# One of a head's 64 row gathers moved from GpSimd to 128 register-addressed transfers on SyncE

## The chip, the cores and the metric

The kernel runs on one core of a Trainium2 chip. The metric is device time in microseconds (us) of one execution, the median of several runs. The engines are TensorE (PE), VectorE (DVE), ScalarE (ACT), GpSimd (POOL) and SyncE (SP).

## What is computed

Four residual layers over x (16 batches, 512 tokens, 128 features): a graph attention, a mixture of 8 experts, a second graph attention, and product-key attention with 8 heads. The change lies in the last:

```python
kv_scores, indices = _pk(x, Wq_pk, pk_keys)          # 16 of 16384 rows per token and head
ind = indices + offsets[None, None, :, None]
k = jnp.einsum('bnhk,bnhkd->bnhd', kv_scores, keys_table[ind])
v = jnp.einsum('bnhk,bnhkd->bnhd', kv_scores, values_table[ind])
sim = jnp.einsum('bihd,bjhd->bhij', q, k)            # causal, softmax over j
out = jnp.einsum('bhij,bjhd->bhid', attn, v)
```

So each token of each head picks 16 rows of a table, and its key and value are sums of these rows, weighted by a softmax. Keys and values lie side by side in `table`: one row is 256 floats, 1 KB.

## The kernel before, in words

There are 16 x 8 = 128 heads H in a row (`HEADS`), each of 4 tiles t (`NT`) of 128 tokens. For each tile VectorE finds the 16 row numbers per token (`find`, last line L936, which writes `row_i`) and adds to `row_ready`. GpSimd (L282 to L293) loops over pairs of heads: per tile it waits for `row_ready`, and for each of two groups of 8 picks it waits for `kv_group` (TensorE has used up what stood in these slots a head ago), then issues 8 indirect transfers at L290. Each fetches one table row for each of the 128 tokens into one of the 64 slots of `rows`. A slot is one pick of one tile, and `row_in` has a semaphore for each group of 8 slots.

TensorE multiplies each slot by a diagonal matrix of the pick's weights (`diag`, written by ScalarE at L620) and sums the 16 products in one bank (`combine`, L423). It waits for `diag_ready` and `row_in` ahead of each 8. After the fourth tile it does the head's attention (`attend`). VectorE and TensorE work ahead: in the turn of head H and tile t, `scores` and `find` make the row numbers of head H+1, tile t, before TensorE combines head H, tile t. The steps of the next batch's first three layers lie between, at fixed places (`UNITS_WITH_STEP`).

SyncE loads the weights and then runs a loop over batches: `load_front(b + 1)` (adjacency at L243 after `adj_used`, x at L246 after `xb_moved`) and `store_y(b)` (L251 after `y_used`, then a wait for `y_out`). The last batch's y is stored tile by tile at L260. `move_stream` on VectorE (L878) waits for `y_out` and, by `xb_moved`, lets x be loaded.

```python
for k in range(GROUP):
    pool.indirect_dma_start(
        rows[:, GROUP * ring + k, :], None, table,
        bass.IndirectOffsetOnAxis(
            ap=row_i[:, par, t, GROUP * g + k:GROUP * g + k + 1], axis=0),
    ).then_inc(row_in[ring], 16)
```

Of the kernel before, what the change touches and what calls it, by code (L numbers as in the profile page):

```python
# [22 lines left out]
U32 = mybir.dt.uint32  # L23
# [3 lines left out]
ds = bass.ds  # L27

P = 128
B, N, D = 16, 512, 128  # L30
NT = N // P
E, HID = 8, 256
HC = HID // P
NH, DK, NKEY = 8, 64, 128
TOPK = 16
NKV = NKEY * NKEY
# [10 lines left out]
GROUP = 8  # L47
GROUPS = TOPK // GROUP
RING = NT * GROUPS
HEADS = B * NH  # L50
HX = D + 2


def program(nc, x, adjT, wgT0, wgT1, wg0, wg1, ac0, ac1, gate_w, gate_b, w1, b1, w2, b2,
            wpkT, keysT, wq, table, wo, out):
    ctx = ExitStack()
    with ctx:
        def sb(name, shape, dt=F32):
            return ctx.enter_context(nc.sbuf_tensor(name, shape, dt))

        def sem(name):
            return ctx.enter_context(nc.semaphore(name))
# [15 lines left out]
        ac_sb = sb("ac_sb", [P, 2, 2])  # L78
        wx = sb("wx", [P, 2, HX])
        wsrc = sb("wsrc", [P, 2, P])  # L80
# [10 lines left out]
        xT = sb("xT", [P, N])  # L91
        hx = sb("hx", [P, NT, HX])
        hid = sb("hid", [P, 4, N])
# [20 lines left out]
        qT = sb("qT", [P, 2, N])  # L114
        kv = sb("kv", [P, 2, NT, 2 * D])
        kT = sb("kT", [P, N])
        rows = sb("rows", [P, RING * GROUP, 2 * D])
        diag = sb("diag", [P, 2, TOPK, P])
        prob = sb("prob", [P, 2, N])
        probT = sb("probT", [P, NT, N])  # L120
# [10 lines left out]
        pick = sb("pick", [P, TOPK, NC])  # L131
        row_f = sb("row_f", [P, TOPK])
        row_i = sb("row_i", [P, 2, NT, TOPK], U32)
# [20 lines left out]
        kv_ps = bank[3]  # L154
# [11 lines left out]
        turn_pool, turn_dve, turn_sp = sem("turn_pool"), sem("turn_dve"), sem("turn_sp")  # L166
# [18 lines left out]
        best_ready, wexp_ready, wgt_ready = sem("best_ready"), sem("wexp_ready"), sem("wgt_ready")  # L185
        row_ready = sem("row_ready")
        row_in = [sem(f"row_in{i}") for i in range(RING)]
        diag_ready, kv_group, kv_copied = sem("diag_ready"), sem("kv_group"), sem("kv_copied")
        kT_ready, kT_copied = sem("kT_ready"), sem("kT_copied")
        s_ready, max_ready, p_ready = sem("s_ready"), sem("max_ready"), sem("p_ready")  # L190
# [35 lines left out]
        def step_of(h, t):  # L226
            return UNITS_WITH_STEP.index((h, t)) if (h, t) in UNITS_WITH_STEP else None


        @block.sync  # L230
        def _(sp):
            sp.sem_inc(y_out, 1)
            sp.dma_start(xb[:, :, :], x_v[:, 0:NT, :]).then_inc(x_in, 16)
            for dst, src in graph_loads:
                sp.dma_start(dst, src).then_inc(graph_weights_in, 16)
            sp.dma_start(adj_sb[:, :, :], adj_v[:, 0:NT, :]).then_inc(adj_in, 16)
            for dst, src in weight_loads:
                sp.dma_start(dst, src).then_inc(weights_in, 16)

            def load_front(f):  # L240
                sp.wait_ge(adj_used, f)
                sp.sem_inc(turn_sp, 1)
                sp.dma_start(adj_sb[:, :, :], adj_v[:, ds(NT * f, NT), :]).then_inc(adj_in, 16)  # L243
                sp.wait_ge(xb_moved, f)
                sp.sem_inc(turn_sp, 1)
                sp.dma_start(xb[:, :, :], x_v[:, ds(NT * f, NT), :]).then_inc(x_in, 16)  # L246

            def store_y(b):
                sp.wait_ge(y_used, NH * (b + 1) + 1)
                sp.sem_inc(turn_sp, 1)  # L250
                sp.dma_start(out_v[:, ds(NT * b, NT), :], yb[:, :, :]).then_inc(y_out, 16)  # L251
                sp.wait_ge(y_out, 16 * (b + 1) + 1)
                sp.sem_inc(turn_sp, 1)

            with sp.Fori(0, B - 1) as b:
                load_front(b + 1)
                store_y(b)
            for t in range(NT):
                sp.wait_ge(y_used, B * NH + t + 1)
                sp.dma_start(out_v[:, NT * (B - 1) + t, :], yb[:, t, :]).then_inc(y_out, 16)  # L260
            sp.wait_ge(y_out, 16 * (B - 1 + NT) + 1)


        @block.gpsimd
        def _(pool):
            pool.memset(ident[:, :], 0.0).then_inc(made, 1)
            pool.memset(causal[:, :], 0.0).then_inc(made, 1)
            pool.wait_ge(made, 2)
            pool.affine_select(out=ident[:, :], in_=ident[:, :], compare_op=ALU.not_equal, fill=1.0,
                               base=0, pattern=[[-1, P]], channel_multiplier=1).then_inc(made, 1)  # L270

            pool.affine_select(out=causal[:, :], in_=causal[:, :], compare_op=ALU.is_ge, fill=CAUSAL_NEG,
                               base=0, pattern=[[-1, P]], channel_multiplier=1).then_inc(made, 1)
            pool.iota(iota_i[:, :], [[1, NC]], base=0, channel_multiplier=0).then_inc(made, 1)
            pool.iota(head_row_i[:, :], [[NKV, NH]], base=0, channel_multiplier=0).then_inc(made, 1)
            pool.wait_ge(made, 6)


            with pool.Fori(0, HEADS // 2) as i:
                for par in range(2):  # L280
                    H = 2 * i + par
                    for t in range(NT):  # L282
                        pool.wait_ge(row_ready, NT * H + t + 1)  # L283
                        for g in range(GROUPS):
                            ring = GROUPS * t + g

                            pool.wait_ge(kv_group, GROUPS * (NT * H + t) + g + 1)  # L287
                            pool.sem_inc(turn_pool, 1)  # L288
                            for k in range(GROUP):
                                pool.indirect_dma_start(  # L290
                                    rows[:, GROUP * ring + k, :], None, table,
                                    bass.IndirectOffsetOnAxis(
                                        ap=row_i[:, par, t, GROUP * g + k:GROUP * g + k + 1], axis=0),  # L293
                                ).then_inc(row_in[ring], 16)
# [3 lines left out]
        def _(pe):  # L298
            mm = nc.tensor.matmul

            pe.wait_ge(graph_weights_in, GRAPH_WEIGHTS)
            for g in range(2):
                last = mm(bank[7][:, 2 * g:2 * g + 2], wgT_sb[g], ac_sb[:, g, :], start=True, stop=True)
# [22 lines left out]
            def project(f, g):  # L326
                pe.wait_ge(xT_ready, 4 * f + 2 * g + 2)
                mm(src_ps[:, :], wsrc[:, g, :], xT[:, :], start=True, stop=True).then_inc(src_ready, 1)
                for t in range(NT):
                    last = mm(hx_ps[t // 2][:, (t % 2) * HX:(t % 2 + 1) * HX], xT[:, t * P:(t + 1) * P],  # L330
                              wx[:, g, :], start=True, stop=True)
                last.then_inc(hx_ready, 1)

            def messages(f, g):
# [3 lines left out]
                for it in range(NT):  # L338
                    for jt in range(NT):
                        last = mm(msg_ps[it // 2][:, (it % 2) * HX:(it % 2) * HX + width],  # L340
                                  att[:, jt, it * P:(it + 1) * P], hx[:, jt, 0:width],
# [69 lines left out]
                mm(sim_ps[:, 0:2 * NKEY], (xT if first else xs)[:, t * P:(t + 1) * P],  # L411
                   pk_w[:, h * 2 * NKEY:(h + 1) * 2 * NKEY], start=True, stop=True).then_inc(sim_ready, 1)

            def combine(H, par, t):

                n = NT * H + t
                pe.wait_ge(kv_copied, n + 1)
                for k in range(TOPK):
                    slot = TOPK * t + k
                    if k % GROUP == 0:  # L420
                        pe.wait_ge(diag_ready, GROUPS * n + k // GROUP + 1)
                        pe.wait_ge(row_in[slot // GROUP], 16 * GROUP * (H + 1))
                    last = mm(kv_ps[:, 0:2 * D], diag[:, t % 2, k, :], rows[:, slot, :],  # L423
                              start=(k == 0), stop=(k == TOPK - 1))
                    if k % GROUP == GROUP - 1:
                        last.then_inc(kv_group, 1)
# [84 lines left out]
            def batch(b, last):  # L511
                for h in range(NH):
                    H = NH * b + h
                    more = not (last and h == NH - 1)
                    if more:
                        query(H + 1, (h + 1) % NH)
                    for t in range(NT):
                        step = None if last else step_of(h, t)
                        if step is not None:
                            early(b + 1, step)  # L520
                        if more:
                            scores(H + 1, (h + 1) % NH, t)
                        combine(H, h % 2, t)
                        if step is not None:
                            late(b + 1, step, t == NT - 1 or step == UP + E)
                        if not more:
                            attend_tile(H, h, h % 2, t)
                    if more:
                        attend(H, h, h % 2)

            with pe.Fori(0, B - 1) as b:
                batch(b, False)
            batch(B - 1, True)


        @block.scalar
        def _(act):
# [12 lines left out]
            def pair_scores(f, g):  # L550

                act.wait_ge(hx_ready, 2 * f + g + 1)
                for q in range(2):
                    last = A(hx[:, 2 * q:2 * q + 2, :].rearrange("p a b -> p (a b)"),
                             hx_ps[q][:, 0:2 * HX], ACT.Copy)
                last.then_inc(hx_copied, 1)
# [132 lines left out]
        def _(dve):  # L689
# [106 lines left out]
            def received(f, g):  # L796
                dve.wait_ge(msg_ready, 2 * f + g + 1)
                msg = [msg_ps[q][:, 0:2 * HX].rearrange("p (a b) -> p a b", b=HX) for q in range(2)]
                if g == 0:
# [271 lines left out]
```

## Time and profile before

| | |
|---|---|
| median of 3 runs | 10426.85 us (10426.74 to 10427.49) |
| the profiled execution's own time | 10425.54 us |
| its span | 10423.4 us |
| GpSimd busy | 7774.2 us, 75% |
| TensorE busy | 7365.8 us, 71% |
| VectorE busy | 5533.4 us, 53% |
| ScalarE busy | 4096.4 us, 39% |
| DMA engines: gathers' queue, SyncE's queue | 36.0%, 0.9% |

The span is what the profile covers; the execution's own time is 2.1 us longer. Busy time doesn't count register and semaphore instructions nor the issue of a transfer, so a "busy" GpSimd is its work on the gathers alone. SPq is SyncE's sequencer. In the timeline the columns are start, duration, engine, line, operation, and in brackets the idle time ahead of it and what ended it.

### The profile page before, as it was taken

To read this page: it belongs to the slowest core of one execution; us is meant where nothing else is said; L and a number is where in the kernel's file an instruction comes from. 1 tells how busy PE (TensorE), PEld (TensorE's weight loads), DVE (VectorE), ACT (ScalarE), POOL (GpSimd) and SP (SyncE) were. 2 spreads that over 40 slices of the span, in tenths; PEclk is the share of its full clock that TensorE was granted. 3 is DMA by queue.
4 is the path that set the end of the run, shared out by engine and by line. 5 is a ranking of instruction groups with operands and counts; after the bars stand their busy time and mean duration, and the time that the engine had idled before them with its cause. 6 is when DMAs were issued, how large, how long until landed. Compare 5 with 4: busy or idle time off the path is not lost.

```text
span 10423.4 us, 113172 instructions
## 1 busy us (share of the span) xinstructions
PE 7365.8 (71%) x29040; PEld 5616.3 (54%) x29040; DVE 5533.4 (53%) x23699; ACT 4096.4 (39%) x12195; POOL 7774.2 (75%) x8202
## 2 busy tenths in 40 slices
PE   6777767777676776767767677676776767767666
PEld 4555555555555555555555555555555555555544
DVE  5555554555555555555555555555555555555543
ACT  3433433344343433434444344343443444334322
POOL 3777777777777777777777777777777777777777
PEclk8888988888888888988888888888888888888888
DMA  2333333333333333333333333333333333333333
GB/s 77 105 105 111 105 111 105 105 112 105 111 106 112 105 105 111 106 111 105 105 112 105 111 105 105 111 106 111 105 105 112 106 111 105 105 111 106 106 105 100
DMA packets 421129, 1111.26 MB, mean 107 GB/s; under 512 B 132627, under 2 KB 149523, under 8 KB 420116
## 3 DMA queue, kind: packets, MB, share of 16 engines
q0 software_dynamic: 393216, 1074.27, 36.0%
q1 hardware_dynamic: 27284, 29.64, 0.9%
q8 instruction: 268, 4.39, 0.2%
q14 instruction: 361, 2.96, 0.1%
HBM read 1099.19 MB, written 4.19 MB: 106 GB/s over the span
## 4 chain that ended last, share of the span: by engine, by line
POOL 72%; issue 24%; PE 2%; POOLq 1%; DVE 1%; ACT 0%; DMA 0%; SPq 0%; DVEq 0%; ACTq 0%
POOL rows L290 72%; PE bank L423 1%; POOLq L287 0%; DMA rows<-table,row_i 0%; PE bank L369 0%; PE bank L436 0%; POOLq L288 0%; PE bank L401 0%; PE bank L359 0%; POOLq L283 0%; PE bank L371 0%; PE bank L340 0%; ACT prob L633 0%; ACT diag L620 0%; DVE nrow L948 0%
## 5 line engine op out<-in xcount | busy, mean ns | idle before, releaser
L290 POOL DMA_INDIRECT rows<-table,row_i x8192 | 7772.9, 949 | 2630.0 <-issue 2624.5
L423 PE MATMUL bank<-rows,diag 128*128 128x256 f32 x16384 | 4602.3, 446 | 1796.8 <-DMA rows<-table,row_i 1752.2
L423 PEld LDWEIGHTS bank<-rows,diag 128*128 128x128 f32 x16384 | 3709.9, 230 | 2645.8 <-issue 1809.2
L620 ACT ACTIVATE diag<-ident,wgt 128x128 f32<-128x128 f32 x8192 | 2441.2, 389 | 3.4 <-DVE wgt L942 3.4
L626 ACT ACTIVATE kv<-bank 128x256 f32<-128x256 f32 x512 | 195.5, 382 | 4777.5 <-PE bank L423 4777.5
L886 DVE MAX8 half<-bank 128x8 f32<-128x128 f32 x1024 | 253.6, 289 | 2395.6 <-PE bank L411 2384.0
L928 DVE TENSOR_TENSOR pick<-bank,pos 128x864 f32<-128x864 f32 x512 | 541.2, 1057 | 17.6
L931 DVE TENSOR_TENSOR pick<-pick,bank 128x864 f32<-128x864 f32 x512 | 539.3, 1053 | 17.7
L934 DVE TENSOR_REDUCE row_f<-pick 128x16 f32<-128x864 f32 x512 | 539.0, 1053 | 17.7
L436 PE MATMUL bank<-kT,qT 128*128 128x128 f32 (+3 forms) x1024 | 406.5, 481 | 160.4 <-DVE kT L960 160.4
L633 ACT ACTIVATE prob<-bank,nrow 128x128 f32<-128x128 f32 (+3 forms) x512 | 269.8, 527 | 607.7 <-DVE nrow L948 607.7
L964 DVE SCALAR_TENSOR_TENSOR yb<-bank,prec,yb 128x128 f32<-128x128 f32 x512 | 144.5, 344 | 673.8 <-issue 673.8
L940 DVE RECIPROCAL wrec<-wsum 128x4 f32<-128x4 f32 x128 | 22.7, 178 | 841.3 <-ACT wexp L611 841.3
L477 PE MATMUL bank<-probT,kv 128*128 128x512 f32 x1016 | 359.3, 502 | 111.1 <-DVE probT L953 111.1
L948 DVE TENSOR_REDUCE nrow<-bank 128x1 f32<-128x128 f32 (+3 forms) x512 | 251.5, 491 | 320.9 <-PE bank L439 320.9
L411 PE MATMUL bank<-pk_w,xs 128*128 128x256 f32 x1016 | 346.8, 425 | 87.9 <-DVE pick L931 86.8
L448 PE MATMUL bank<-ident,prob 128*128 128x128 f32 x1280 | 251.9, 295 | 162.0 <-ACT prob L633 156.5
L477 PEld LDWEIGHTS bank<-probT,kv 128*128 128x128 f32 x1016 | 207.0, 215 | 269.1 <-issue 237.3
L369 PE MATMUL bank<-w_sb,hid 128*128 128x128 f32 x2048 | 351.2, 294 | 0.0
L953 DVE COPY probT<-bank 128x128 f32<-128x128 f32 (+3 forms) x512 | 248.9, 486 | 156.6 <-PE bank L448 144.4
L369 PEld LDWEIGHTS bank<-w_sb,hid 128*128 128x128 f32 x2048 | 277.3, 190 | 100.9 <-issue 53.6
L401 PE MATMUL bank<-xs,wq_sb 128*128 128x512 f32 x256 | 181.0, 796 | 201.5 <-DVE yb L964 153.9
(131 smaller groups left out, 7816.3 us busy)
## 6 DMA issues: line engine op xcount, KB each, us to landing
rows<-table,row_i POOLq DMA_INDIRECT x8192
adj_sb<-adjT SPq DMA_DIRECT2D x16, 1024.0 KB, 5.7
xb<-x_in SPq DMA_DIRECT2D x16, 256.0 KB
out<-yb SPq DMA_DIRECT2D x15, 256.0 KB, 3.0
w_sb<-w SPq DMA_DIRECT2D x2, 1024.0 KB
rows<-wpkT SPq DMA_DIRECT2D x1, 512.0 KB
rows<-keysT SPq DMA_DIRECT2D x1, 512.0 KB
wq_sb<-wq SPq DMA_DIRECT2D x1, 512.0 KB
```

The costliest lines, as they stand in the source:

```text
L290: pool.indirect_dma_start(rows[:, GROUP * ring + k, :], None, table, bass.IndirectOffsetOnAxis(ap=row_i[:, par, t, GROUP * g + k:GROUP * g ...
L369: mm(o, hid[:, (HC * e + c) % 4, t * P:(t + 1) * P], w2_sb[:, e, c, :], start=(c == 0), stop=False)
L411: mm(sim_ps[:, 0:2 * NKEY], (xT if first else xs)[:, t * P:(t + 1) * P], pk_w[:, h * 2 * NKEY:(h + 1) * 2 * NKEY], start=True, stop=True). ...
L423: last = mm(kv_ps[:, 0:2 * D], diag[:, t % 2, k, :], rows[:, slot, :], start=(k == 0), stop=(k == TOPK - 1))
L436: mm(s_ps[it % 2][:, 0:(it + 1) * P], q, kT[:, 0:(it + 1) * P], start=True, stop=False, skip_group_check=True)
L477: last = mm(qoy_ps[:, jt * P:N], kv[:, par, jt, D:2 * D], probT[:, jt, jt * P:N], start=(jt == 0), stop=(jt == NT - 1), skip_group_check=True)
L620: last = A(diag[:, t % 2, k, :], ident[:, :], ACT.Copy, scale=wgt[:, par, t, k:k + 1])
L633: A(prob[:, it % 2, 0:w], s_ps[it % 2][:, 0:w], ACT.Exp, bias=nrow[:, it:it + 1], accum_out=psum_row[:, it:it + 1]).then_inc(p_ready, 1)
L886: c = [mark(V.max(half[:, 0, p, 0:8], sim[p])) for p in range(2)]
L928: c = mark(V.tensor_tensor(pick[:, :, :], iota_ps.unsqueeze(1).to_broadcast(shape), pos[:, :].unsqueeze(2).to_broadcast(shape), ALU.is_equal))
L931: V.tensor_tensor(pick[:, :, :], pick[:, :, :], cand[:, 1, :].unsqueeze(1).to_broadcast(shape), ALU.mult).then_inc(sim_used, 1)
L934: c = mark(V.tensor_reduce(row_f[:, :], pick[:, :, :], AX.X, ALU.add))
```

## The change

The sixteenth pick of the fourth tile of every head (`LAST`, slot 63) is no longer gathered by GpSimd. SyncE fetches it: it waits for the fourth tile's `row_ready`, moves the 128 row numbers into one partition (`last_i`) by a transfer, waits for it, and then, in four chunks of 32, loads 32 numbers into registers and issues 32 transfers of one table row each into `last_rows`. There are two buffers of `last_rows`, for even and odd heads, each with a semaphore of its own. TensorE waits for the 128 transfers of its head ahead of the sixteenth matmul. The loads and the store of a batch now stand between the chunks of its first head.

```diff
-        rows = sb("rows", [P, RING * GROUP, 2 * D])
+        rows = sb("rows", [P, LAST, 2 * D])
+        last_rows = sb("last_rows", [P, 2, 2 * D])
+        last_i = sb("last_i", [1, 2, P], U32)
...
+            def last_indices(H, par):
+                sp.wait_ge(row_ready, NT * (H + 1))
+                sp.sem_inc(turn_sp, 1)
+                sp.dma_start(last_i[0:1, par, :], row_i[:, par, NT - 1, TOPK - 1:TOPK],
+                             allow_slow_non_contiguous=True).then_inc(last_i_in, 16)
+                sp.wait_ge(last_i_in, 16 * (H + 1))
+                sp.sem_inc(turn_sp, 1)
+                sp.wait_ge(kv_group, RING * H + 1)
+                sp.sem_inc(turn_sp, 1)
+
+            def last_chunk(par, c):
+                _, picks = nc.values_load_multi_w_load_instructions(
+                    last_i[0:1, par, c * CHUNK:(c + 1) * CHUNK], engines=(mybir.EngineType.SP,),
+                    min_val=0, max_val=NKV - 1, skip_runtime_bounds_check_because="picked from NKV rows")
+                for r, pick in enumerate(picks):
+                    p = c * CHUNK + r
+                    sp.dma_start(last_rows[p:p + 1, par, :], table[ds(pick, 1), :]).then_inc(last_in[par], 16)
+
+            def batch(b, first, last):
+                for h in range(NH):
+                    last_indices(NH * b + h, h % 2)
+                    for c in range(CHUNKS):
+                        last_chunk(h % 2, c)
+                        if (h, c) == (0, 0):
+                            if not last:
+                                load_adj(b + 1)
+                            if not first:
+                                store_y(b - 1)
+                        if (h, c) == (0, 1) and not last:
+                            load_x(b + 1)
...
                             for k in range(GROUP):
+                                if GROUP * ring + k == LAST:
+                                    continue
                                 pool.indirect_dma_start(
...
-                        pe.wait_ge(row_in[slot // GROUP], 16 * GROUP * (H + 1))
-                    last = mm(kv_ps[:, 0:2 * D], diag[:, t % 2, k, :], rows[:, slot, :],
+                        pe.wait_ge(row_in[slot // GROUP], 16 * min(GROUP, LAST - slot) * (H + 1))
+                    if slot == LAST:
+                        pe.wait_ge(last_in[par], 16 * P * (pair + 1))
+                    row = last_rows[:, par, :] if slot == LAST else rows[:, slot, :]
+                    last = mm(kv_ps[:, 0:2 * D], diag[:, t % 2, k, :], row,
```

GpSimd's order at a head's fourth tile, before:

```order
L287 ISA [waits row_ready]
L290 DMA rows<-table,row_i 128x256 [waits kv_group]
L290 DMA rows<-table,row_i 128x256 x7
L287 REGISTER_ALU
L290 DMA rows<-table,row_i 128x256 [waits kv_group]
L290 DMA rows<-table,row_i 128x256 x7
```

And now (L333 is the gather's line in the changed kernel):

```order
L328 ISA [waits row_ready]
L333 DMA rows<-table,row_i 128x256 [waits kv_group]
L333 DMA rows<-table,row_i 128x256 x7
L328 REGISTER_ALU
L333 DMA rows<-table,row_i 128x256 [waits kv_group]
L333 DMA rows<-table,row_i 128x256 x6
```

The tile's last run has lost one gather of eight. SyncE's loop over batches before, whole:

```order
L255 ISA
L243 ISA [waits adj_used]
L243 DMA adj_sb<-adjT 128x4x512
L246 ISA [waits xb_moved]
L246 DMA xb<-x_in 128x4x128
L249 ISA
L251 ISA [waits y_used]
L251 DMA out<-yb 128x4x128
L252 ISA
L255 REGISTER_ALU [waits y_out]
L255 COMPARE_AND_BRANCH
```

Now, in the same loop, the end of the first chunk of a batch's first head and the start of its second (each row costs the two L280 rows that repeat; L250 is the adjacency load, L260 the store):

```order
L250 ISA [waits adj_used]
L250 DMA adj_sb<-adjT 128x4x512
L260 ISA [waits y_used]
L260 DMA out<-yb 128x4x128
L261 ISA
L275 TENSOR_LOAD last_i [waits y_out]
L280 ISA
L280 DMA last_rows<-table 1x256
```

The loads and the store have come to stand among the rows' transfers, and the second chunk waits for the store's landing. On TensorE a fourth tile's second half of combining now ends so:

```order
L469 MATMUL bank<-rows,diag 128x256 [waits row_in7]
L469 MATMUL bank<-rows,diag 128x256 x6
L467 ISA
L469 MATMUL bank<-last_rows,diag 128x256 [waits last_in0]
L434 ISA
```

Where eight matmuls stood behind one wait there are seven, and the eighth has a wait of its own.

## Rows read from the trace of the kernel before

**Rows 1.** The page: busy time of the engines, and the chain by engine.
```profile
PE 7365.8 (71%) x29040; PEld 5616.3 (54%) x29040; DVE 5533.4 (53%) x23699; ACT 4096.4 (39%) x12195; POOL 7774.2 (75%) x8202
...
POOL 72%; issue 24%; PE 2%; POOLq 1%; DVE 1%; ACT 0%; DMA 0%; SPq 0%; DVEq 0%; ACTq 0%
```

**Rows 2.** Line 290: duration min/median/max in ns, first and last start; what ended idle time.
```profile
L290 POOL DMA_INDIRECT rows<-table,row_i x8192: 942/946/1877, 137.1 to 10403.9; - x200
...
  issue: 2624.5, 8174
  PE bank L423: 4.9, 16
```

**Rows 3.** Timeline where head 7 ends on GpSimd; head 8 begins at 778.81.
```profile
775.62 0.38 DVE L936 CAST row_i<-row_f 128x16 uint32<-128x16 f32 x1
...
778.81 0.95 POOL L290 DMA_INDIRECT rows<-table,row_i  x1 [0.30 <-issue]
```

**Rows 4.** The page's costliest groups: busy us, mean ns | idle before, releaser.
```profile
L423 PE MATMUL bank<-rows,diag 128*128 128x256 f32 x16384 | 4602.3, 446 | 1796.8 <-DMA rows<-table,row_i 1752.2
```

**Rows 5.** Stretches: length, GpSimd busy (instructions), TensorE clock, DMA share, GB/s.
```profile
1448.00:1456.00 8.00, 5.86 (x8) 0.81 0.74 240
...
1464.00:1472.00 8.00, 6.10 (x7) 0.79 0.40 113
```

**Rows 6.** SyncE's waits: us in total, times, longest.
```profile
SPq L250 <- DVE yb L964: 9413.1, 15, 631.1
```

**Rows 7.** Line 235, small loads at the start: durations, and landing after issue.
```profile
L235 SPq DMA_DIRECT2D ac_sb<-ac x2: 432/432/432, 2.3 to 2.8; - x2
...
DMA to landing us min/median/max: 2.0/2.2/2.7
```

**Rows 8.** Line 246, the loop's x load with its address in registers.
```profile
L246 SPq FUSED_REGOPS  x15: 37/37/43, 170.5 to 9162.2; - x15
L246 SPq MOVE xb<-x_in x15: 29/29/29, 170.6 to 9162.3; - x15
L246 SPq DMA_DIRECT2D xb<-x_in x15: 372/373/393, 170.6 to 9162.3; - x15
```

**Rows 9.** Timeline: the fourth tile's row numbers of head 0.
```profile
161.09 0.17 DVE L936 CAST row_i<-row_f 128x16 uint32<-128x16 f32 x1
```

**Rows 10.** Line 238, the weight loads at the start.
```profile
L238 SPq DMA_DIRECT2D b_sb<-b x2: 288/321/354, 7.0 to 7.4; - x2
...
L238 SPq DMA_DIRECT2D rows<-wpkT x1: 553/553/553, 4.7 to 4.7; - x1
...
L238 SPq DMA_DIRECT2D gb_sb<-gate_b x1: 337/337/337, 6.6 to 6.6; - x1
```

**Rows 11.** SyncE's timeline at the start.
```profile
2.33 0.91 SPq L235 DMA_DIRECT2D ac_sb<-ac  x2
```

**Rows 12.** Timeline where head 9 begins on GpSimd (858.86).
```profile
858.86 0.94 POOL L290 DMA_INDIRECT rows<-table,row_i  x1 [0.30 <-issue]
...
861.44 0.17 DVE L936 CAST row_i<-row_f 128x16 uint32<-128x16 f32 x1
```

**Rows 13.** Timeline of SyncE, and of VectorE's first use of x, in batch 1.
```profile
802.41 0.41 SPq L251 DMA_DIRECT2D out<-yb  x1
805.67 0.38 SPq L243 DMA_DIRECT2D adj_sb<-adjT  x1
815.91 0.37 SPq L246 DMA_DIRECT2D xb<-x_in  x1
...
824.12 0.87 DVE L736 BATCH_NORM_STATS2 stats<-xb 128x6 f32<-128x128 f32 x4
```

**Rows 14.** GpSimd's timeline while the 1 MB adjacency load of batch 2 runs.
```profile
1448.48 0.95 POOL L290 DMA_INDIRECT rows<-table,row_i  x1 [0.31 <-issue]
1449.73 0.95 POOL L290 DMA_INDIRECT rows<-table,row_i  x1 [0.30 <-issue]
```

**Rows 15.** Timeline behind the last gather: TensorE has combined, ScalarE copies.
```profile
10412.21 0.38 ACT L626 ACTIVATE kv<-bank 128x256 f32<-128x256 f32 x1 [13.27 <-PE bank L423]
```

More of the change, by code:

```diff
@@ L51 @@
 HX = D + 2
+LAST = NT * TOPK - 1
+CHUNK = 32
+CHUNKS = P // CHUNK
 def program(nc, x, adjT, wgT0, wgT1, wg0, wg1, ac0, ac1, gate_w, gate_b, w1, b1, w2, b2,
@@ L187, in program @@
         row_in = [sem(f"row_in{i}") for i in range(RING)]
+        last_i_in = sem("last_i_in")
+        last_in = [sem(f"last_in{par}") for par in range(2)]
         diag_ready, kv_group, kv_copied = sem("diag_ready"), sem("kv_group"), sem("kv_copied")
@@ L238, in _, with load_adj @@
                 sp.dma_start(dst, src).then_inc(weights_in, 16)
-            def load_front(f):
+            def load_adj(f):
                 sp.wait_ge(adj_used, f)
@@ L243, in load_front, with load_x @@
                 sp.dma_start(adj_sb[:, :, :], adj_v[:, ds(NT * f, NT), :]).then_inc(adj_in, 16)
+            def load_x(f):
                 sp.wait_ge(xb_moved, f)
@@ L253, in store_y @@
                 sp.sem_inc(turn_sp, 1)
-            with sp.Fori(0, B - 1) as b:
-                load_front(b + 1)
-                store_y(b)
+            def last_indices(H, par):
[26 more added lines that the diff above has]
+                            load_x(b + 1)
+            batch(0, True, False)
+            with sp.Fori(1, B - 1) as b:
+                batch(b, False, False)
+            batch(B - 1, False, True)
             for t in range(NT):
@@ L412, in scores, with combine @@
                    pk_w[:, h * 2 * NKEY:(h + 1) * 2 * NKEY], start=True, stop=True).then_inc(sim_ready, 1)
-            def combine(H, par, t):
+            def combine(H, pair, par, t):
                 n = NT * H + t
@@ L522, in batch @@
                             scores(H + 1, (h + 1) % NH, t)
-                        combine(H, h % 2, t)
+                        combine(H, NH // 2 * b + h // 2, h % 2, t)
                         if step is not None:
```

## The prediction

> **What bounds the kernel now.** I read the page's busy line and chain first, then the line of the gathers, then SyncE's waits, then the places in time where the new work will lie.
>
> The chain that ended last is GpSimd for 72% and "issue" for 24% [rows 1]. GpSimd's line 290 has 8192 gathers with a median of 946 ns, and before 8174 of them the engine waited for nothing that the profile shows, 2624.5 us in all; only 16 waits, 4.9 us together, were for TensorE [rows 2]. Each is 0.95 us of work with 0.30 of issue ahead of it, 1.25 us [rows 3]. From 137.1 to 10403.9 are 8191 steps, so one gather costs 10266.8 / 8191 = **1.253 us** on average and one head (64 gathers) 80.2 us. What is around it is fixed: 137.1 us ahead of the first gather, 19.5 us from the last one's start to the end (10423.4 - 10403.9).
>
> Nothing else is near. TensorE is busy 71% and waits for gathered rows, 1752.2 us in all [rows 4]. The 16 DMA engines are 40% busy in an ordinary stretch [rows 5]. SyncE is idle: it waited 9413.1 us of the span in one place [rows 6]. So the only thing that counts is how often GpSimd issues, unless the new work makes another engine need over 78.8 us a head.
>
> **What is removed.** In GpSimd's order the last run of a head's fourth tile falls from 8 gathers to 7. That is 128 gathers in 128 heads: 128 x 1.253 = **160.4 us** off the chain, all of it, since their engine waits for nobody. The period becomes 63 x 1.253 = 78.9 us. On TensorE one matmul more stands behind the last gather (its row now comes from elsewhere): +0.4 us once, by the profile's mean of 446 ns [rows 4].
>
> **What is added on SyncE,** per head.
> (a) One transfer of 128 row numbers into one partition, waited for. The nearest row is the load of 128 x 2 numbers: issue 0.43, landing 2.0 us [rows 7]. 2.4 us.
> (b) Four register loads of 32 numbers. The trace has none. From below: 128 register moves of 0.029 us [rows 8], 3.7 us. From above: each number costs as much as the cheapest small access of a compute engine to on-chip memory that computes something, VectorE's cast of 16 numbers a partition, 0.17 us [rows 9]: 21.8 us. I take 4 x 0.17 + 128 x 0.029 = 4.4 us, near the lower end, because the 32 numbers lie side by side and one instruction asks for them, as one cast asks for 16. I hold this price to be the weakest of the sum.
> (c) 128 row transfers. Each has register work ahead of it: for the x load it starts at 170.5 and its transfer at 170.6, 0.1 us [rows 8]. The transfer instruction itself was 0.288 for the 1 x 1024 load (the shorter of the two b_sb), 0.337 for the 1 x 8 one [rows 10], and 0.373, at most 0.393, for 128-partition loads with a register address [rows 8]. Between two issues lie some 0.045 us: two of 0.432 [rows 7] take 0.91 together [rows 11]. I take 0.288, the other transfer of one contiguous row issued back to back: 0.433 us, 55.4 us a head. From above 0.538 us, 68.9 us.
> Sum: S = 2.4 + 4.4 + 55.4 = **62 us**, with ends at 2.4 + 3.7 + 55.4 = 61.5 and 2.4 + 21.8 + 68.9 = 93. Against 78.9 us of GpSimd, the middle is hidden. The hidden part is lost when S passes 78.9, and it costs more than it saved when S passes 79.7 (worked out below).
>
> The Trainium skill ("DMA: Bandwidth & Descriptors", section Latency and other measured facts) puts the floor of a tensor load at about 600 ns; with it (b) would be 2.4 us and S 60, no other result.
>
> **Is it in time?** SyncE may start when VectorE has the fourth tile's numbers: 775.62 + 0.38, that is 2.8 us before GpSimd starts head 8 at 778.81 [rows 3], and 2.75 us after it starts head 9 (861.6 against 858.86) [rows 12]. It is done 65 us into the head at the latest; TensorE needs the row some 80 us in, when the head's last gather has landed. 15 us to spare. In the first head the numbers come at 161.3, 24 us after the first gather [rows 9], so its rows are ready 86 us in, some 6 us late for TensorE; but VectorE's first three tiles of numbers for head 9 are ready long before GpSimd asks (the fourth only is needed at +60 us and comes at +2.8), so GpSimd doesn't feel it and TensorE, 71% busy, catches up within a few heads.
>
> **What moves on SyncE's queue.** At a batch's start store and loads now stand between chunks of rows. Before, the store went at 802.41, adjacency (after the store had landed) at 805.67 and x at 815.91 [rows 13]. Now chunk 0 is done at 778.8 - 2.8 + 2.4 + 15 = 793.4, adjacency goes at once (earlier), the store waits for y as before and the wait for its landing, to 805.6, delays the end of chunk 1 to 821, and x goes there, 5 us later than before. VectorE reads x from 824.1 on [rows 13]; x may land a microsecond too late for it, which costs nothing, since GpSimd has the numbers it needs next. Chunks 2 and 3 end at 852, 73 us into the head, 7 us before they are wanted. No other engine queues behind these waits: SyncE's queue holds nothing else.
>
> **Do the small transfers slow the gathers?** I cost that at nothing. While the 1 MB adjacency load runs, the DMA engines are 74% busy (1448 to 1456) [rows 5], and gathers go on at 1.25 us [rows 14]. To cancel the gain they would have to become 160.4 / 8064 = 20 ns longer, each.
> The Trainium skill says in the same page (section Issuing engines are not separate DMA queues) that a second issuing engine only saves the time to initiate a transfer, usually small beside the transfer. By that the sum would be near zero; here initiating is what the chain is made of [rows 1], so the trace speaks against it.
>
> **Rivals.**
> 1. *Slower: the register loads fetch number by number.* Place: SyncE, the four loads of 32 ahead of each chunk. With the mid price of a transfer, 0.337 [rows 10], a row costs 0.482; with 0.17 for each number [rows 9], S = 2.4 + 21.8 + 61.7 = 85.9 us. Then SyncE sets the period. Time: first numbers 161.3, plus 128 S, plus some 3 us of store wait in 14 batches, plus 13.6 behind the last row (2.0 landing, 0.4 matmul, and 11.2 from TensorE's end of combining at 10412.2 to the span's end [rows 15]), which is 217 + 128 S = **11212 us**. It equals the span before at S = 79.7; with the low row price that is 0.171 us a number, with the mid price 0.122. For it: the trace shows no register load at all, and 0.12 us a number is little for a trip to memory. Against it: one instruction names all 32. 0.22.
> The Trainium skill ("Runtime: NRT & Kernel Launch", section Instruction fetch mechanics) speaks for this rival: about 200 ns a register, even in bulk, for loads from device memory. By that figure S would be 2.4 + 25.6 + 55.4 = 83 and the time about 10890. No run here shows it yet.
> 2. *Slower: the row transfers are dear.* The queue fills and each issue costs 0.553, as the 512 KB loads did behind other loads [rows 10]: S = 128 x 0.698 + 6.8 = 96.1 us, 12518 us. For it: 128 in a row, never seen in this trace. Against it: each moves only 1 KB. 0.07.
> 3. *No gain: the gathers lengthen* by some 20 ns from 16384 more transfers: 10425 us, or part of that. The pitch beside the 1 MB load [rows 14] speaks against it. 0.04.
> 4. That TensorE is late by its new wait in every head: only where S is over 78, and then it is rival 1 or 2; no chance of its own.
>
> **How the numbers follow.** The forecast has 0.67. Sum: span 10423.4 - 160.4 + 0.4 = 10263.4; the profiled execution took 2.1 us more than its span and the median of the runs is 1.3 above it, so **10267 us**. Its own range is 10255 to 10300 (the gathers' price is known to 1%, with a little contention above). Since cases of both signs share the chance, the range given reaches into rival 1 up to S = 85.4 (217 + 128 x 85.4 = 11148): it takes in the forecast, rival 3 and half of rival 1, and leaves out the rest of rivals 1 and 2, some 0.18. What a measurement of this kernel tells from no change is 0.2%, 21 us. Faster: the forecast, 0.02 of rival 3: 0.69. Within: 0.02 of rival 3, and S between 79.5 and 79.9, 0.02: 0.04. Slower: the rest of rivals 1 and 2, 0.27.
>
> **What would show it.** Right: 8064 gathers still 1.25 us apart, none waiting for TensorE; SyncE waiting for the numbers (VectorE) once a head, some 15 us; its row transfers near 0.43 us apart. Wrong: TensorE's matmul with the new rows waits for a DMA, in every head; SyncE never waits for VectorE; GpSimd waits for TensorE. A register load of over 4 us is rival 1, a row pitch over 0.56 rival 2, a gather pitch of 1.27 rival 3.

## The result, and the profile after

The changed kernel takes **10267.15 us** (median of 4 runs, 10266.71 to 10267.83) against 10426.8 us before (10426.23 to 10427.49): 0.9847 of it, 95% interval 0.983 to 0.9864. The forecast was 10267. The profiled execution has a span of 10266.0 us, 157.4 less than before.

The page after: busy time, and the chain by engine (against [rows 1]).

```profile
PE 7439.8 (72%) x29040; PEld 5667.5 (55%) x29040; DVE 5529.6 (54%) x23699; ACT 4097.4 (40%) x12195; POOL 7657.9 (75%) x8074
...
POOL 60%; issue 22%; PE 8%; DVE 6%; ACT 1%; DMA 1%; POOLq 1%; SPq 0%; DVEq 0%; ACTq 0%
```

The chain is still GpSimd and its issue. TensorE and VectorE have 14% of it now, which could mean that a second bound is near; an experiment below tests that. (The share isn't steady: the same kernel, profiled once more as `e11_changed_again`, has PE 5% and DVE 3%.) The line of the gathers (against [rows 2]): durations min/median/max in ns, first and last start, then the idle time ahead and what ended it.

```profile
L333 POOL DMA_INDIRECT rows<-table,row_i x8064: 942/946/1798, 135.7 to 10248.8; - x197
...
  issue: 2576.5, 8016
  PE bank L469: 7.9, 26
  DVE row_i L982: 6.7, 22
```

8064 gathers, still of 946 ns. Their pitch is (10248.8 - 135.7) / 8063 = 1.254 us. 48 waits for others end in some 0.3 us each, which is the issue time that stands ahead of any gather. So GpSimd loses nothing by waiting for others. The span's 157.4 us are 153.7 between first and last gather, 1.4 ahead of the first and 2.3 behind the last one.

SyncE's waits after (us in total, times, longest), against [rows 6]:

```profile
SPq L266 <- DVE row_i L982: 1756.0, 127, 150.0
SPq L270 <- DMA last_i<-row_i: 210.0, 128, 2.5
SPq L259 <- DVE yb L1010: 106.2, 15, 8.8
SPq L262 <- DMA out<-yb: 32.9, 15, 2.9
```

Once a head SyncE waits for VectorE's numbers: without the first wait of 150.0, 1606 / 126 = 12.7 us of a head. The price of its instructions: line 280, the rows,

```profile
L280 SPq FUSED_REGOPS  x16384: 37/37/51, 165.0 to 10233.4; - x200
L280 SPq MOVE last_rows<-table x16384: 29/29/39, 165.1 to 10233.5; - x200
L280 SPq DMA_DIRECT2D last_rows<-table x16384: 224/225/316, 165.2 to 10233.6; - x200
```

line 275, the register loads,

```profile
L275 SPq TENSOR_LOAD <-last_i x512: 2026/2121/2329, 162.9 to 10218.3; - x171
```

and line 267, the index transfer, with its landing:

```profile
L267 SPq DMA_DIRECT2D last_i<-row_i x128: 486/492/540, 160.0 to 10169.6; - x128
...
DMA to landing us min/median/max: 1.9/2.1/3.1
```

SyncE's timeline, of an ordinary head (5033 on) and of the first head of batch 1 (765 to 841):

```profile
5033.07 0.49 SPq L267 DMA_DIRECT2D last_i<-row_i  x1
5037.59 59.85 SPq L280 DMA_DIRECT2D last_rows<-table  x128
...
765.59 0.49 SPq L267 DMA_DIRECT2D last_i<-row_i  x1
770.11 12.94 SPq L280 DMA_DIRECT2D last_rows<-table  x32
783.40 0.40 SPq L250 DMA_DIRECT2D adj_sb<-adjT  x1
790.44 0.43 SPq L260 DMA_DIRECT2D out<-yb  x1
796.05 13.08 SPq L280 DMA_DIRECT2D last_rows<-table  x32
809.38 0.41 SPq L255 DMA_DIRECT2D xb<-x_in  x1
812.04 28.87 SPq L280 DMA_DIRECT2D last_rows<-table  x64
```

A head's work on SyncE is 5037.59 + 59.85 - 5033.07 = **64.4 us** of the 79.0 that GpSimd takes. The loads start 15.6 us apart (5035.4, 5050.9, 5066.5, 5082.1 in the trace), so a chunk is 2.1 us of load and 13.5 us for 32 rows, 0.42 us a row.

### The profile page after: what moved, and what is told of

Its sections match the earlier page's. It is cut to its first block, busy times and chain, and to the rows that moved or that the text cites. A ratio compares the mean times of both kernels' runs of the same rounds, so it can differ in the third digit from the quotient of the medians.

```text
span 10266.0 us, 163591 instructions
## 1 busy us (share of the span) xinstructions
PE 7439.8 (72%) x29040; PEld 5667.5 (55%) x29040; DVE 5529.6 (54%) x23699; ACT 4097.4 (40%) x12195; POOL 7657.9 (75%) x8074
## 3 DMA queue, kind: packets, MB, share of 16 engines
q1 hardware_dynamic: 78484, 46.56, 1.7%
## 4 chain that ended last, share of the span: by engine, by line
POOL 60%; issue 22%; PE 8%; DVE 6%; ACT 1%; DMA 1%; POOLq 1%; SPq 0%; DVEq 0%; ACTq 0%
POOL rows L333 60%; PE bank L469 3%; PE bank L482 1%; PE bank L383 1%; DMA rows<-table,row_i 1%; DVE pick L974 1%; DVE pick L977 1%; DVE row_f L980 1%; PE bank L444 1%; PE bank L412 0%; ACT diag L666 0%; DVE att L809 0%; PE bank L402 0%; PE bank L485 0%; PE bank L414 0%
## 5 line engine op out<-in xcount | busy, mean ns | idle before, releaser
L333 POOL DMA_INDIRECT rows<-table,row_i x8064 | 7656.6, 949 | 2591.1 <-issue 2576.5
L469 PE MATMUL bank<-rows,diag 128*128 128x256 f32 x16128 | 4445.2, 440 | 1504.0 <-DMA rows<-table,row_i 1472.9
L469 PEld LDWEIGHTS bank<-rows,diag 128*128 128x128 f32 x16128 | 3599.6, 226 | 2317.3 <-issue 1138.7
L482 PE MATMUL bank<-kT,qT 128*128 128x128 f32 (+3 forms) x1024 | 467.6, 545 | 198.2 <-DVE kT L1006 198.2
L454 PE MATMUL bank<-pk_w,xs 128*128 128x256 f32 x1016 | 375.0, 455 | 87.9 <-DVE pick L977 87.2
L444 PE MATMUL bank<-xs,wq_sb 128*128 128x512 f32 x256 | 221.7, 963 | 202.9 <-DVE yb L1010 153.9
```

The source lines that it names most:

```text
L333: pool.indirect_dma_start(rows[:, GROUP * ring + k, :], None, table, bass.IndirectOffsetOnAxis(ap=row_i[:, par, t, GROUP * g + k:GROUP * g ...
L444: mm(qoy_ps[:, :], wq_sb[:, h * D:(h + 1) * D], xs[:, :], start=True, stop=True)\
L469: last = mm(kv_ps[:, 0:2 * D], diag[:, t % 2, k, :], row, start=(k == 0), stop=(k == TOPK - 1))
L482: mm(s_ps[it % 2][:, 0:(it + 1) * P], q, kT[:, 0:(it + 1) * P], start=True, stop=False, skip_group_check=True)
```

## The experiments

The chips differ a little: the kernel before ran at a median of 10427, 10433 and 10448 us beside the three groups of runs. So kernels are compared by their ratio to it, or within one group. Executions of one kernel on one chip spread too, by up to 12 us, and by 27 us in `e9_half_gather`: a difference of a few us is not to be read from single executions.

### Is SyncE's work really free?

`e1_left_out` drops the pick altogether.

```diff
-                    last_indices(NH * b + h, h % 2)
                     for c in range(CHUNKS):
-                        last_chunk(h % 2, c)
...
-                for k in range(TOPK):
+                picks = TOPK - 1 if t == NT - 1 else TOPK
+                for k in range(picks):
```

> The sixteenth pick of the fourth tile is neither fetched nor combined: GpSimd issues 63 gathers a head as in the changed kernel, SyncE has only its loads and stores, TensorE has 15 matmuls in that tile. Theory A (the number of gathers that GpSimd issues sets the time, and SyncE's 64.4 us of work a head is free): 10266 us, within 3 us of the changed kernel's 10267. Theory B (SyncE's 16384 transfers also slow others a little, and the gain would be larger without them): 10 us or more below 10267.

Measured: 10272.36 us beside 10432.64, **0.9847** (0.983 to 0.9863). The gathers:

```profile
L331 POOL DMA_INDIRECT rows<-table,row_i x8064: 942/946/1875, 135.4 to 10245.5; - x197
```

`e2_sp_work_only` does the opposite: SyncE fetches its rows and TensorE waits for them, and GpSimd still gathers all 64 slots.

```diff
-                                if GROUP * ring + k == LAST:
-                                    continue
...
-                    row = last_rows[:, par, :] if slot == LAST else rows[:, slot, :]
+                    row = rows[:, slot, :]
```

> SyncE fetches the 128 rows a head as in the changed kernel and TensorE waits for them, but GpSimd gathers all 64 picks and TensorE uses those. Theory A (SyncE's work is free, only the gather taken away counts): the time of the kernel before, 10427 us, within 2 us. Theory B (its transfers contend with the gathers): 10 us or more above it, and a gather pitch above 1.253 us.

Measured: 10436.55 us beside 10432.64, 1.0003 (0.9993 to 1.0013). The gathers:

```profile
L331 POOL DMA_INDIRECT rows<-table,row_i x8192: 942/946/1893, 135.4 to 10409.4; - x200
```

Without SyncE's rows the ratio is that of the changed kernel. With the rows, and no gather removed, it is that of the kernel before. So the gain is the removed gather's, and the 16384 transfers cost nothing that these runs can tell from zero. How small a cost they would miss: e2's median is 3.9 us above that of the kernel before, and its interval reaches to 14 us; e1 and e2 differ by 164.2 us, where the gathers alone make 128 x 1.2539 = 160.5; the pitches are 1.2539 us (e1, no rows) and 1.2543 us (e2, with rows) on one chip, and 0.4 ns, were it real, would be 3 us. So contention takes a few us at most by the medians and under 14 by the interval, of a gain of 160. Theory B (10 us or more) is not borne out, though e2's interval alone doesn't shut it out; its second sign, a pitch above 1.253 us, tells nothing, since e1 has one too.

### Is a second bound near?

`e8_two_left_out` is e1 with one pick more left out (`TOPK - 2`, and slots from `LAST - 1` on are not gathered); SyncE fetches no rows in it either.

> The fifteenth and the sixteenth pick of the fourth tile are neither fetched nor combined: 62 gathers a head, 14 matmuls in that tile. Theory A: 10266 - 128 x 1.253 = 10106 us, the next step costs what the first one gave. Theory C (the changed kernel is already near a second bound, the loop of TensorE and VectorE, whose share of the chain has risen to 14%): less than 120 us below the kernel with one pick left out, above 10146.

Measured: 10114.4 us beside 10432.64, 0.9695 (0.9678 to 0.9711), and 158 us below e1. The second gather gives as much as the first. Its chain shows how a share can mislead:

```profile
POOL 62%; issue 22%; DVE 8%; PE 6%; DMA 1%; ACT 1%; POOLq 1%; DVEq 0%; SPq 0%; ACTq 0%
```

The line of its gathers:

```profile
L331 POOL DMA_INDIRECT rows<-table,row_i x7936: 942/947/1910, 135.3 to 10098.3; - x199
...
  DVE row_i L979: 14.9, 49
```

VectorE has 8% of the chain by the way it is followed back, but GpSimd waits for it 49 times, 0.3 us each. Theory C falls: TensorE and VectorE don't bound the head at 77.7 us. (SyncE, with its rows, isn't tested at this length; the next runs do that from its own side.)

### Where does SyncE's work stop being hidden?

Three runs add row transfers behind the 128, into a tile that nobody reads (the edit with n = 16, 32, 64, in chunks of up to 32, with a wait that guards the tile from one head to the next):

```diff
+            def more_rows(H, par, c, n):
+                _, picks = nc.values_load_multi_w_load_instructions(
+                    last_i[0:1, par, c * CHUNK:c * CHUNK + n], engines=(mybir.EngineType.SP,),
+                    min_val=0, max_val=NKV - 1, skip_runtime_bounds_check_because="picked from NKV rows")
+                for r, pick in enumerate(picks):
+                    p = c * CHUNK + r
+                    sp.dma_start(spare[p:p + 1, :], table[ds(pick, 1), :]).then_inc(spare_in, 16)
```

> SyncE issues 16 more row transfers a head behind the 128, into a tile nobody reads. By the price of a register load (0.33 us and 0.056 us a number) and of a row (0.42 us): S = 64.4 + 1.2 + 6.7 = 72.3 us, below GpSimd's 79.0. Theory A: no change, 0.985 of the kernel before. Rival (SyncE's idle time is needed for something else, so the edge comes earlier): slower than the changed kernel by over 0.2%.

> 32 more row transfers a head: S = 64.4 + 15.6 = 80.0 us, and some 0.8 us for the wait that guards the spare tile, as in the run with 192 rows, whose period was 96.4. That is just over GpSimd's 79.0 us. Theory A: SyncE sets the period, 80.8 us a head, some 217 + 128 x 80.8 = 10560 us, less the last head's 16 us: 10540 us, 1.011 of the kernel before; SyncE hardly waits for VectorE any more. Rival (slack elsewhere absorbs the excess of 2 us a head): 0.985 of the kernel before.

> SyncE issues 64 more row transfers a head, behind the 128, into a tile nobody reads: two more chunks of 15.6 us, S = 64.4 + 31.2 = 95.6 us against the 79.0 us that GpSimd needs. Theory A with the law of the prediction (217 + 128 S, less the last head's 31 us that nobody waits for): 12420 us, GpSimd waiting for others, SyncE never for VectorE. Rival (more transfers in a row make each dearer, as the queue fills): a row pitch above 0.42 us within a chunk and over 12700 us. Rival (SyncE's lateness is absorbed by the work done ahead): under 12000 us.

| rows a head | us | beside | ratio |
|---|---|---|---|
| 144 | 10272.95 | 10427.31 | 0.9852 (0.9823 to 0.988) |
| 160 | 10775.48 | 10427.31 | 1.0334 (1.0304 to 1.0364) |
| 192 | 12650.06 | 10432.64 | 1.2126 (1.2101 to 1.215) |

With 144 rows nothing is lost that two runs (10267.08 and 10278.83) can tell; `e7_spread16`, with the 128 rows of the changed kernel on the same chip, took 10268.68. With 160 the whole gain is gone and 3.3% more. SyncE's waits in that run:

```profile
SPq L274 <- DMA last_i<-row_i: 248.6, 128, 3.3
SPq L270 <- DVE row_i L997: 150.9, 1, 150.9
SPq L268 <- DMA spare<-table: 142.9, 114, 1.7
SPq L264 <- DMA out<-yb: 92.8, 15, 7.9
```

VectorE is waited for once, at the start, and never again. SyncE is the bound, and each head's matmul with the new rows waits for it. The first two starts of heads below are 81.7 us apart, and a batch's first head (5465.60) takes 91.5:

```profile
5218.74 0.49 SPq L271 DMA_DIRECT2D last_i<-row_i  x1
...
5300.45 0.48 SPq L271 DMA_DIRECT2D last_i<-row_i  x1
...
5465.60 0.49 SPq L271 DMA_DIRECT2D last_i<-row_i  x1
...
5484.56 0.41 SPq L252 DMA_DIRECT2D adj_sb<-adjT  x1
5485.24 0.42 SPq L262 DMA_DIRECT2D out<-yb  x1
5494.84 13.08 SPq L292 DMA_DIRECT2D last_rows<-table  x32
...
5557.07 0.52 SPq L271 DMA_DIRECT2D last_i<-row_i  x1
```

My expectation of 10540 missed by 235 us, and most of that is seen here. The head takes 81.7 in place of 80.8 (115 us in all), and the first head of a batch 9.8 more than an ordinary one, where I had 3 (some 100 us): the store is issued by 5485.7, and between it and chunk 1's first row at 5494.84 lie its landing and a load of 2.1 us. With all of this the starts of the 128 heads are 82.9 us apart on average. For 192 rows the same two terms (period 96.4 in place of 95.6, some 8 us more in a batch's first head) make about 180 of the 230 us between the expected 12420 and 12650. Another part is the last head, from which I had taken off the time of the added rows as something that nobody waits for: SyncE issues the last four stores of y behind them (at 12645.98, 3.5 us before the span's end; with 160 rows at 10772.94). The row transfer doesn't get dearer with more of them in a head; in the run with 192:

```profile
L292 SPq DMA_DIRECT2D last_rows<-table x16384: 224/225/314, 165.2 to 12614.6; - x200
```

That is the duration of the changed kernel, and the 8192 added ones have the same median of 225. So rival 2 of the prediction is refuted for rows of 1 KB, up to 192 a head. TensorE's waits for the new rows are 3666.5 us there, 46.1 at most, so the work done ahead hides lateness but no rate: the rival that lateness is absorbed fails too.

### What does a register load cost, and what a gather?

`e6_chunk8` sets `CHUNK = 8` and keeps the batch's loads and store at their places.

> Sixteen register loads of 8 numbers in place of four of 32 (which take 2.12 us each), the batch's loads and store at the same places. Rival 1's mechanism in its pure form (number by number, 0.066 us each, nothing fixed): 0.53 us a load, S stays near 64 us and the time at 10267. The prediction's form (a fixed trip to memory for each instruction and little for each number): about 2 us a load, S = 64.4 + 12 x 2 = 88 us and 217 + 128 x 88 = 11500 us. Between the two the trace gives the fixed part and the slope.

Measured: 10291.55 us beside 10448.3, 0.9851. The loads:

```profile
L275 SPq TENSOR_LOAD <-last_i x2048: 686/781/995, 164.0 to 10258.0; - x187
```

32 numbers take 2.122 us on this chip, 8 take 0.781: (2.122 - 0.781) / 24 = **0.056 us a number** and 0.33 fixed. Two points always lie on a line; the third is in the run with 144 rows, which loads 16 numbers at once:

```profile
L279 SPq TENSOR_LOAD <-last_i x128: 1218/1228/1387, 225.9 to 10244.1; - x128
```

The line gives 0.33 + 16 x 0.056 = 1.23 us, and 1.228 was measured. So most of a load goes number by number, which is rival 1's mechanism, at a third of the 0.17 us that the rival put. The prediction's own sum had the same form, 0.17 us for each load and 0.029 for each number, and both prices were about half of what they are. (What the expectation above calls the prediction's form, some 2 us a load however few its numbers, is not what the prediction had put.)

`e9_half_gather` adds to GpSimd one gather a head of 64 rows (partitions 0 to 63), into a tile nobody reads:

```diff
                                 if GROUP * ring + k == LAST:
+                                    pool.indirect_dma_start(
+                                        spare[0:64, :], None, table,
+                                        bass.IndirectOffsetOnAxis(
+                                            ap=row_i[0:64, par, t, k:k + 1], axis=0),
+                                    ).then_inc(spare_in, 16)
                                     continue
```

> The changed kernel with one gather more a head on GpSimd, of 64 rows (partitions 0 to 63) in place of 128, into a tile nobody reads. It prices a gather by its rows. If a gather costs by its rows: some 0.47 + 0.30 us a head, 98 us more than the changed kernel, and the shortest gathers in the trace take some 0.5 us. If its cost is fixed: 1.25 us a head, 160 us more, back at the kernel before.

Measured: 10445.11 us beside 10448.3, 0.9997 (0.9986 to 1.0007), back at the kernel before. (Seven of its eight executions lie from 10442 to 10447, and the profiled one took 10419.45.) The added gathers:

```profile
L334 POOL DMA_INDIRECT spare<-table,row_i x128: 899/903/908, 215.1 to 10400.5; - x128
```

0.903 us for 64 rows, 0.946 for 128. With the issue ahead of it (0.305 each) an added gather costs 1.21 us, 154.6 us for 128 of them; beside the changed kernel in the same group (10290.65, below) the run took 154.5 more. A gather's price on GpSimd is nearly all fixed between 64 and 128 rows, so next to nothing is gained by giving SyncE half of one: a pick has to move whole.

`e7_spread16` describes each row as 16 pieces of 16 numbers.

```diff
-                    sp.dma_start(last_rows[p:p + 1, par, :], table[ds(pick, 1), :]).then_inc(last_in[par], 16)
+                    sp.dma_start(last_rows[p:p + 1, par, :].rearrange("o (a b) -> o a b", a=16),
+                                 table[ds(pick, 1), :].rearrange("o (a b) -> o a b", a=16)).then_inc(last_in[par], 16)
```

> The changed kernel with each row transfer described as 16 pieces of 16 numbers in place of one row of 256. In the changed kernel's trace a row transfer costs three packets on SyncE's queue (51200 more than before for 16384 rows and 128 index loads) and 0.225 us of issue. If the description decides how a row is spread: 32 packets or so a row, an issue of 0.29 us or more, S up by 8 us to some 73 us, and the time unchanged at 0.985 of the kernel before, since S stays below 79.0. If the time rises by over 0.2%, the small packets slow the gathers' landing or the gathers.

Measured: 10268.68 us beside 10427.31, 0.9848. SyncE's queue has the very packets of the changed kernel, and the issue still takes 0.225 us:

```profile
q1 hardware_dynamic: 78484, 46.56, 1.7%
```

The edit changed nothing that the profile shows, so it says nothing on what a spread row would cost. That stays open. The three packets a row of the expectation are wrong: the runs with added rows show two (see the last section below).

### A version that beats both

SyncE has 12.7 us of each head to spare, so the 64 us that a further pick takes are saved up in five heads. `e10_extra_pick` lets it fetch, in the fourth head of each batch, the sixteenth pick of the third tile too.

```diff
+SPARE = 3 * TOPK - 1
+XH = 3
...
                 for h in range(NH):
+                    if h == XH:
+                        spare_pick(b)
                     last_indices(NH * b + h, h % 2)
...
-                                if GROUP * ring + k == LAST:
+                                if GROUP * ring + k == LAST or (GROUP * ring + k == SPARE and h == XH):
```

> In one head of each batch (the fourth) SyncE also fetches the sixteenth pick of the third tile, ahead of the head's usual one; GpSimd issues 62 gathers in that head. SyncE's work is 8 x 64.4 + 64 = 579 us a batch of 631, so it has room on average, but its rows come some 35 us late for TensorE in that head and up to 20 us late in the next two. Theory A (only GpSimd's count matters, and the work done ahead hides such lateness): 16 x 1.254 = 20 us below the changed kernel, 0.998 of it. Theory C (the lateness reaches GpSimd through the row numbers): no gain or a loss, with GpSimd waiting for VectorE's row numbers some 16 times.

> The changed kernel as it is, beside the others on the same chip: 0.9847 of the kernel before.

Measured beside 10448.3: the changed kernel again (`e11_changed_again`) 10290.65 us (10289.32 to 10291.41), 0.9849; with the extra pick **10274.05 us** (10271.92 to 10274.71), 0.9833. All 5 runs lie below all 5 of the other; the medians differ by 16.6 us (0.998), the spans of the profiled executions by 19.3, at the same gather pitch of 1.257 us, at which 16 gathers fewer are 20.1 us. The difference is under the 0.2% that the prediction took as the least that a measurement tells; it rests on the two separate groups of five and on the count. TensorE's waits for the late rows, and then, from the line of the gathers, what GpSimd sees of it:

```profile
PE bank L502 <- DMA last_rows<-table: 620.3, 44, 38.7
```

```profile
  DVE row_i L1015: 8.5, 28
```

TensorE waits 44 times, up to 38.7 us; GpSimd 28 times, 0.3 us each. A lateness of half a head is hidden as long as SyncE has time to make up for it. The chain of this run passes through SyncE for 19%, and of SyncE's waits for VectorE, without the first, 595 us are left, 37 us a batch: too little for one more pick in every batch.

## Why the prediction was right, point by point

- *What bounds it.* Right. GpSimd's count of gathers, shown from both sides: a pick left out without SyncE's work (0.9847), SyncE's work without the pick (1.0003), a second pick left out (as much again).
- *What is removed.* 128 x 1.253 = 160.4 us; the medians differ by 159.65. The profiled spans differ by 157.4, and the 3 us between lie in the pitch (1.2543 after, 1.2534 before: 7 us) and, the other way, ahead of and behind the gathers (3.7 us). The same pitch is 1.2539 to 1.2571 in the later groups of runs, and executions of one kernel on one chip differ by more than 7 us, so these 0.9 ns can be neither laid to the change nor cleared of it.
- *The number.* That 10267 was met to 0.2 us is luck. The span was 2.6 us over the 10263.4 of the sum, and what I added for the way from the span to the median, 2.1 + 1.3 us, came out as 1.15.
- *One matmul more at the end, +0.4 us.* Wrong, though it weighs nothing: TensorE waited for all 8 gathers of a group before too, so 8 matmuls stood behind the last gather, and 7 and 1 stand there now.
- *SyncE's sum, S = 62.* Measured 64.4. (a) the index transfer 2.4: 2.3 (5033.07 to the load at 5035.4). (b) the register loads 4.4: **8.5**, the term that was mis-sized, as I feared; the load goes number by number at 0.056 us. (c) 128 rows 55.4: 54, but by other parts: the transfer takes 0.225 and not 0.288, and the gaps and register work 0.19 and not 0.145. Two errors that cancel. None of this could show in the time, which is the same for any S under some 79.
- *In time.* In the first head TensorE was to be 6 us late. The changed kernel has that wait once, 4.7 us, and never again:

```profile
  DMA last_rows<-table: 9.8, 2
```

  (TensorE's matmul 4.7 and its weight load 5.1.) Later heads have the spare time that SyncE's waits show, 12.7 us where I had 15.
- *The batch's start.* The x load was to go out 42 us into head 8 and its rows to end 73 us in. By the mean pitch head 8 now starts at 135.7 + 8 x 79.02 = 767.9: the x load went at 809.38, 41.5 us in, and the last row at 840.9, 73.0.
- *Rival 1* had the mechanism right and the price wrong: 0.056 us a number, where it needed 0.12 to 0.17. The Trainium skill ("Runtime: NRT & Kernel Launch", section Instruction fetch mechanics) gives about 200 ns a register for loads from device memory; these came from on-chip memory, and the slope measured here is a little over a quarter of it. That a load in bulk costs by its registers is borne out in the main: 32 numbers cost 0.066 us each and 8 cost 0.098, the difference being the fixed 0.33.
- *Rival 2* fell: 0.225 us each, with 128 or with 192 in a head. *Rival 3*, the whole gain lost to longer gathers, fell with e1 and e2; a few us of contention they can't tell from zero.
- *The edge.* I put break-even at S = 79.7. 144 rows (72 us) keep the gain, 160 rows (81.7) lose 3.3%. The law behind it, 217 + 128 S, gives 10675 us there with the measured S, 1% under the 10775 measured, mainly since a batch's store holds SyncE 10 us and not 3. Taking the loss of 348 us off in 128 heads, 2.7 us each, I estimate break-even at S = 79.0.
- *The small transfers beside the gathers.* The Trainium skill's rule ("DMA: Bandwidth & Descriptors", section Issuing engines are not separate DMA queues), that a second issuing engine only saves the time to initiate, is right here in its first half. But this time was the whole bound, and to call it small would have hidden the gain.

## What to carry to other kernels

When one engine's issue of gathers is the whole period, an idle queue is worth using even at 50 times the price: 64.4 us of SyncE bought 1.25 us of GpSimd, 128 times. Price the helper's work per period, with the register loads counted by the number, and compare it with the bound's period; lateness is harmless while work is done ahead, but a rate 5% too slow (heads 82.9 us apart on average, against 79.0) turns the gain of 1.5% into a loss of 3.3%. Where the helper has a rest per period that is too small for a whole unit, save it up over several periods (five heads here) before giving up.

## What the runs showed of the hardware that I had not expected

- A gather of 64 rows costs GpSimd 0.903 us and one of 128 rows 0.946.
- A register load on SyncE takes 0.33 us and 0.056 us for each number: 0.781, 1.228 and 2.122 us for 8, 16 and 32.
- A one-row transfer with its address in registers is issued every 0.42 us, of which only 0.225 are the transfer instruction, and with 192 a head they are no dearer each.
- A one-row transfer of 1 KB makes 2 packets on SyncE's queue. The changed kernel has 78484 of them and the run with 144 rows, which has 2048 row transfers more and no other index transfer, 4096 more:

```profile
q1 hardware_dynamic: 82580, 48.67, 1.8%
```

  The runs with 160 and 192 rows have 8192 and 16384 more, again 2 a row. Of the 51200 packets that the changed kernel has over the 27284 before, the 16384 rows are then 32768, and 18432 are left for the 128 index transfers: 144 for each one of 128 numbers. `e10_extra_pick` agrees: 2048 rows and 16 index transfers more make 4096 + 2304 = 6400, and it has 84884.
